# Single-bank matmul jobs placed at other points of the attention loop

## The edit

The tables of query-key and projection jobs get one list for each kind of step. In even steps query-key goes from places (0, 0) and (1, 1) to (0, 3) and (3, 3), projection from (2, 2) and (3, 0) to (1, 3) and (2, 3), the six fc1 jobs to the places in the diff, and three of the value jobs one place later. In odd steps query-key goes to (0, 3) and (2, 3) and projection to (1, 3) and (2, 1). VectorE's read-out moves with its job, and the second part of the query-key split stays two places behind the first.

```diff
-QK_AT = [(0, 0), (1, 1)]
-PROJ_AT = [(2, 2), (3, 0)]
+QK_AT = [[(0, 3), (3, 3)], [(0, 3), (2, 3)]]
+PROJ_AT = [[(1, 3), (2, 3)], [(1, 3), (2, 1)]]
 ROWS_AT, INV_AT = [(6, 1), (14, 1)], [(6, 3), (14, 3)]
 
-V_AT = [[(12, 2), (12, 2)], [(12, 2), (13, 2)]]
-V_T_AT = [[(13, 0), (13, 2)], [(15, 0), (15, 2)]]
-
-
-FC1_AT = [[(7, 1), (7, 2), (9, 0), (9, 2), (11, 3), (12, 0)],
+V_AT = [[(12, 2), (12, 3)], [(12, 2), (13, 2)]]
+V_T_AT = [[(13, 1), (13, 3)], [(15, 0), (15, 2)]]
+
+
+FC1_AT = [[(5, 1), (5, 3), (7, 3), (8, 3), (10, 3), (11, 3)],
           [(7, 0), (7, 1), (10, 0), (10, 3), (11, 0), (11, 2)]]
...
-            add("qk", n, QK_AT[n])
+            add("qk", n, QK_AT[s][n])
...
-            add("proj", n, PROJ_AT[n])
+            add("proj", n, PROJ_AT[s][n])
...
-                        if early and before in QK_AT:
-                            split(j, QK_AT.index(before), True)
+                        if early and before in QK_AT[s]:
+                            split(j, QK_AT[s].index(before), True)
```

## What the kernel has to compute

```python
y = silu(conv1x1(x, cv1_w))
a, bf = (y[:, :C], y[:, C:])
for i in range(N_BLOCKS):          # 3 layers, C = 128, 4 heads
    bf = bf + attention(bf, qkv_w[i], proj_w[i], pe_w[i])
    bf = bf + fmffn(bf, fc1_w[i], fc1_b[i], cw[i], fc2_w[i], fc2_b[i])
return silu(conv1x1(jnp.concatenate([a, bf], axis=1), cv2_w))
...
def attention(x, qkv_w, proj_w, pe_w):     # n = h * w = 1024
    attn = softmax(einsum('bhdn,bhdm->bhnm', q, k) * SCALE, axis=-1)
    out = einsum('bhdj,bhij->bhdi', v, attn) + dwconv3x3(v, pe_w)
    return conv1x1(out, proj_w)
def fmffn(...):                            # fc1, gelu, 4x4 rfft2, product, irfft2, fc2
```

## The kernel as it stood

| what | value |
|---|---|
| median of 3 runs | 4969.36 us (4969.27 to 4970.97) |
| profiled execution, its time / its span | 4969.18 / 4967.4 us |
| TensorE matmul, busy | 4166.9 us (84%) |
| VectorE, busy | 3831.5 us (77%) |
| ScalarE, busy | 3729.6 us (75%) |
| GpSimd, busy | 2378.3 us (48%) |
| chain that ended last | PE 31%, issue 22%, DVE 16%, ACT 11%, POOL 7% |
| granted TensorE clock, mean | 0.949 |

### One profiled run, no edit

One profiled execution on the slowest core, in us unless ns is written; L12 is line 12 of the kernel. 1 busy time (PEld: TensorE's weight loads), 2 busy tenths in 40 slices (PEclk: granted clock), 3 DMA queues, 4 the chain that ended last, 5 costly groups with the idle time before them and its releaser, 6 DMA issues.

```text
span 4967.4 us, 70526 instructions
## 1 busy us (share of the span) xinstructions
PE 4166.9 (84%) x17522; PEld 1490.6 (30%) x17522; DVE 3831.5 (77%) x4911; ACT 3729.6 (75%) x6655; POOL 2378.3 (48%) x3621
## 2 busy tenths in 40 slices
PE   3898788888888888888888888888888888888887
PEld 1333222332232233223223323322332332233234
DVE  7894387878878887887888788788878878888732
ACT  1221398888888888888888888888888888888842
POOL 6400005436544743754564374456437445643754
PEclk9897799999999999999999999999999999999988
DMA  5324323112121221222112121211312121121135
GB/s 207 144 110 174 92 48 68 30 26 44 27 46 26 35 38 25 48 52 46 27 33 40 24 46 27 40 33 27 71 26 46 27 36 36 25 46 27 21 141 202
DMA packets 128912, 283.50 MB, mean 57 GB/s; under 512 B 31088, under 2 KB 37744, under 8 KB 121712
## 3 DMA queue, kind: packets, MB, share of 16 engines
q1 hardware_dynamic: 128624, 280.95, 23.9%
HBM read 189.76 MB, written 91.10 MB: 57 GB/s over the span
## 4 chain that ended last, share of the span: by engine, by line
PE 31%; issue 22%; DVE 16%; ACT 11%; POOL 7%; DVEq 1%; ACTq 1%; DMA 0%; POOLq 0%; SPq 0%
PE bank L1469 8%; PE pv_ps L1501 7%; DVE neg_max L1270 6%; PE max_ps L1516 5%; ACT max_ps L1203 5%; PE s_ps L1487 4%; ACT prob L1193 4%; PE bank L1451 3%; DVE att L1308 3%; POOL z L1098 2%; POOL z L1046 2%; POOL tmp L1046 1%; ACT hid L1180 1%; DVE hid L1351 1%; POOL hid L1046 1%
## 5 line engine op out<-in xcount | busy, mean ns | idle before, releaser
L1270 DVE TENSOR_REDUCE neg_max<-max_ps 128x1 f32<-128x1024 f32 x1536 | 1865.1, 1217 | 518.0 <-PE max_ps L1516 466.9
L1193 ACT ACTIVATE prob<-s_ps 128x512 f32<-128x512 f32 x3072 | 1757.5, 613 | 539.8 <-PE s_ps L1487 523.7
L1203 ACT ACTIVATE max_ps<-max_ps,neg_max 128x1024 f32<-128x1024 f32 x1536 | 1698.0, 1105 | 81.0 <-DVE neg_max L1270 78.6
L1516 PE MATMUL max_ps<-k_st,q_st 96*128 96x512 bf16 x3072 | 955.2, 393 | 340.9 <-ACT max_ps L1203 320.6
L1487 PE MATMUL s_ps<-q_st,k_st 99*128 99x512 bf16 x3072 | 1173.0, 392 | 79.2 <-ACT prob L1193 59.0
L1501 PE MATMUL pv_ps<-prob,v_t 128*32 128x512 f32 x6144 | 865.6, 637 | 1.0 <-ACT prob L1193 1.0
L1098 POOL TENSOR_TENSOR z<-tmp 128x256 f32<-128x256 f32 x144 | 100.9, 726 | 1480.5 <-DVE tmp L1359 1478.6
L1487 PEld LDWEIGHTS s_ps<-q_st,k_st 99*128 99x128 bf16 x3072 | 298.8, 97 | 1114.7 <-ACT prob L1193 836.2
L1046 POOL TENSOR_TENSOR tmp<-hid 128x512 f32<-128x512 f32 (+1 forms) x288 | 332.6, 1208 | 588.5 <-ACT hid L1180 574.1
L1308 DVE SCALAR_TENSOR_TENSOR att<-v,w_pe,att 128x496 f32<-128x496 f32 (+3 forms) x768 | 593.4, 773 | 0.1
L1469 PE MATMUL bank<-z,w_fc 128*128 128x256 f32 (+3 forms) x2304 | 516.4, 359 | 46.8 <-DVE v L1336 24.8
(11 more groups left out here) (125 smaller groups left out, 3886.0 us busy)
## 6 DMA issues: line engine op xcount, KB each, us to landing
parts_scratch<-parts SPq DMA_DIRECT2D x48, 768.0 KB, 4.5
q_st<-parts_scratch SPq DMA_DIRECT2D x288, 128.0 KB, 6.8
k_st<-parts_scratch SPq DMA_DIRECT2D x288, 128.0 KB, 7.3
xa<-in_x SPq DMA_DIRECT2D x32, 1024.0 KB, 7.9
norm<-inv_scratch SPq DMA_DIRECT2D x384, 64.0 KB, 2.0
x_scratch<-xa SPq DMA_DIRECT2D x16, 1024.0 KB, 4.1
x<-x_scratch SPq DMA_DIRECT2D x12, 1024.0 KB, 5.6
fc_freq_scratch<-fc_f SPq DMA_DIRECT2D x3, 3072.0 KB, 9.8
```

The costliest lines, as they stand in the source:

```text
L1193: nc.scalar.activation(prob[c % 2][:, h, :], s_ps[i % 2][:], ACT.Exp).then_inc(prob_ready, 1)
L1203: nc.scalar.activation(max_ps[unit % 2][:], max_ps[unit % 2][:], ACT.Exp, bias=neg_max[:, odd, unit:unit + 1], accum_out=row_sum[:, odd, u ...
L1270: nc.vector.tensor_reduce(neg_max[:, odd, unit:unit + 1], max_ps[unit % 2][:], op=ALU.max, axis=AX.X, negate=True).then_inc(max_ready, 1)
L1516: last = nc.tensor.matmul(max_ps[unit % 2][:, keys], q_st[at][0:KQ, h, first:first + P], k_st[at][0:KQ, h, keys], start=True, stop=True)
```

## Forecast, written ahead of the run

The image loop, with TensorE, ScalarE and VectorE almost locked together, sets the time. Gains of 1.3 and 0.7 us less 1.0 us charged net 1.0 us a pair, times 24 pairs: 4969 to 4945 us, range 4895 to 4990.

## Timing with the edit

Run time stayed within half a per cent, down by 0.32%.

The changed kernel takes 4954.79 us in the median of 8 runs (4949.37 to 4956.93), the kernel before 4970.16 us beside it. The ratio is 0.9968, 95% interval 0.9957 to 0.9979: 0.3% faster, by about 15 us. The profiled execution took 4949.4 us with a span of 4947.6 us, at a mean granted TensorE clock of 0.934, where the kernel before had 0.949.

A forecast was written before the change was run, and what follows sets the result against it.

The forecast's parts named there:

- Query-key and projection off the places with maxima and values, 0.7 us a pair: Both kinds of step: query-key and projection jobs leave the maxima and value places, taken as 0.7 us gained a pair.
- The two fc1 jobs taken apart, 1.3 us a pair gained: Even step, chunk 7: separating the jobs, off the value place, removes the copy and about half the second job, some 1.3 us.
- The second query-key split, 1.0 us charged: Even steps: about 2.8 us of VectorE moves to places where a convolution tap follows each maximum; charged 1.0 us a pair.
- The case in which the split's 2.8 us are passed on whole: VectorE already full in chunks 3 to 7: pair loses 0.8 us, about 4989 us; chance given only for slower, 0.27.
- No wait for GpSimd: Earlier fc1 copies, chunk 5 near 2022 us: GpSimd's transform pieces end at 2018.9 and 2031.7 us, so no wait.
- the net of 24 us: Whole kernel: gains less the charge give 1.0 us a pair, times 24 pairs, 24 us off 4969.

## Looking back

### Why the time came out inside the range, from terms that were wrong

The kernel became 15 us faster (4970.2 to 4954.8 us), where 24 us were forecast, 4969 to 4945. The prediction added up gains and charges for a pair of steps (an even and an odd one, 24 pairs in all, each step of 16 chunks). The cause of the gain is the move of the query-key and projection jobs in odd steps: that part alone made the kernel 51 us faster (4919.98 us). The even steps gave back about 36 us of it. Most of that is due to the later four of the six fc1 jobs: with these alone put back the changed kernel takes 4925.42 us, 29 us less.

- *Query-key and projection off the places with maxima and values, 0.7 us a pair.* The forecast was that these jobs leave the places with maxima and value matmuls in both kinds of step. The direction was right and the size was not. In odd steps alone it is worth 51 us over 24 pairs, 2.1 us a pair. Four chunks of the odd step hold 18.9 us of TensorE work; they took 21.0 us in the profiled step before and 19.1 us after. TensorE had been late at some places and early at others: ScalarE waited 2.6 us for its scores there, and TensorE 2.8 us for ScalarE to free maxima tiles. After the change ScalarE's wait is 1.1 us. The term could have been read from that idle time of 2.2 us. One of the four odd jobs did not leave such a place: the second projection went to place 1 of chunk 2, where the value matmuls stand, and that chunk, which now holds two jobs instead of one, is the only one of the four that became longer, from 4.65 to 5.07 us on average.
- *The same move in even steps.* The forecast did not tell the two kinds of step apart, and that was the error. Chunks 0 to 3 of the even step fell by 2.8 us on average (20.86 to 18.04). But the step's first eight chunks kept their length: 40.04 us before, 39.78 after, 40.10 with fc1 at its old places. The stretch of convolution taps behind gave the gain back, because VectorE has about the same work in the eight chunks together (37.9 us in one step before, 37.5 after), and what it no longer does in the first four it does in the next four. There it was already busy for 18.73 of 19.10 us, and now is for 21.63 of 21.80. With the eight taps there cut to one element, this part of the step became 3.0 us shorter and the kernel took 4870.1 us. What the moved even query-key, projection and value jobs are worth by themselves, with fc1 at its old places, is not resolved: 4929.6 us with them and 4920.0 without, with overlapping intervals.
- *The two fc1 jobs taken apart, 1.3 us a pair gained.* This step failed. The forecast was that the two jobs, apart and off the place with the value matmuls, take a copy and half a job off the path. But the first job, at place 1 of chunk 5, again stands behind value matmuls. And the forecast read the chain at chunk 7, where the copy came at once, and assumed the same in chunk 5. There the copy started 2.1 us after its matmul was done, behind a maximum and a tap, and the next job waited 1.89 us for the bank. The Trainium skill, "TensorE: Matmul & The Clock Gate", section "Architectural detail", says that VectorE's queue is strictly first in, first out; the trace agrees, as the copy starts only behind the maximum at 2007.49 us and the tap at 2008.62 us. Still, the first two jobs are not what costs: chunk 7 lost what chunk 5 gained in length, and leaving them at the new places while the other four went back made 4925.4 us, against 4929.6 with all six back.
- *The last four fc1 jobs.* The forecast had no term for them, and in the changed kernel they cost about 1.2 us a pair (29 us). Without a job in chunk 9, where VectorE sets the pace, TensorE works 3.48 of 5.70 us, and the granted clock falls from 1.00 to a mean of 0.74 in chunk 10. That chunk took 5.19 us on average, and 4.09 with the four jobs back and no time at the lower of the clock's two levels, 1.2 GHz. The difference, 1.1 us times 24 pairs, is 26 us. The Trainium skill, "TensorE: Matmul & The Clock Gate", Part 1, says that the clock is throttled unless activity releases it; the trace agrees in the direction, with the lower clock after the chunk that lost its jobs. That the lower clock and not the job itself makes chunk 10 long shows within the changed kernel: in 18 of 22 even steps the clock fell, and the chunk took 5.22 to 6.59 us; in the other four it did not, and the same chunk took 4.08. In the kernel before, the same six fc1 places cost nothing that can be measured (4969.9 us, ratio 1.0002, 0.9989 to 1.0015), although the clock fell there too, in 13 of 22 steps, and chunk 10 took 4.86 us on average instead of 4.08. There the even step became only 0.4 us longer, as other chunks became shorter; in the changed kernel the same move made it 0.9 us longer, with chunk 9 longer as well (5.31 to 5.62 us). Why chunk 9 differs is open.
- *The second query-key split, 1.0 us charged.* The charge was for VectorE's split of the second query-key job, which moves in among the taps. Not confirmed at that size: placed a chunk earlier, ahead of the taps, with the even projections as in odd steps, it made chunks 4 to 7 of the even step 1.2 us shorter (21.74 to 20.49) and chunks 0 to 3 longer by 0.6. The kernel took 4945.8 us, 9 us or 0.4 us a pair less than the changed kernel, with overlapping intervals. The case in which the split's 2.8 us are passed on whole did not come.
- *No wait for GpSimd.* Right: the piece that the first fc1 copy needs ended at 2007.05 us and the copy began at 2009.89; over the whole kernel the copies waited 8.1 us for GpSimd, and 7.5 us in the kernel before.

So the net of 24 us came near 15 us by luck: a gain in odd steps taken at a third of its size met a gain of fc1 that did not come and a loss, from the later fc1 jobs, that had no term.

### What to carry to other kernels

Before pricing a move of jobs between places, measure for each stretch which engine has no idle time: in the odd step TensorE had 2.2 us to recover and a better order recovered nearly all of it, while in the even step VectorE's queue was full (18.73 of 19.10 us), and what was won ahead of that stretch was given back in it. A job that shares one buffer should stand where the engine that empties it has a short queue: here one such job waited 1.89 us, though putting the first two jobs back as well gained nothing (4925.4 and 4929.6 us). And moving matmuls out of a stretch that another engine sets can let TensorE's clock fall in the stretch behind, as after the chunk in which it worked 3.48 of 5.70 us; look at the granted clock by stretch in both traces.

### What the runs showed of the hardware that was not expected

VectorE's recorded durations hold more than its work. In the kernel with small taps, the same operation on one element a partition, each time behind a maximum, is recorded with 0.23 us and with 1.06 us:

```profile
1979.33 1.22 DVE L1270 TENSOR_REDUCE neg_max<-max_ps 128x1 f32<-128x1024 f32 x1
1980.47 0.23 DVE L1310 SCALAR_TENSOR_TENSOR att<-v,w_pe,att 128x1 f32<-128x1 f32 x1
1980.62 1.21 DVE L1270 TENSOR_REDUCE neg_max<-max_ps 128x1 f32<-128x1024 f32 x1
1981.75 1.06 DVE L1310 SCALAR_TENSOR_TENSOR att<-v,w_pe,att 128x1 f32<-128x1 f32 x1
```

So a VectorE that is busy for 18.83 of 19.00 us may still have room in it, and the run that took the taps away says more of its limit than its busy share does.

The second surprise is how regularly the clock fell behind one chunk with fewer matmuls: in 18 of 22 even steps of the changed kernel, for 61.7 us of chunk 10 in all, and in none with the four fc1 jobs put back.
